# A selective scan beside gated experts: another order of the prologue, and another last step

## What was changed

- The first six chunks (four before) run on batch 0 first, so the ring of weight buffers has six places.
- Batch 1 is normalised on ScalarE instead of GpSimd. Its turning, projection and routing move from before step 3 into steps 2 to 6, its delta and `u` into steps 5, 8 and 9. GpSimd's `drive(1)` now comes ahead of `weigh(0)`, and TensorE's first down products come after step 3's projections.
- A few small operations of VectorE are written in other forms or moved to ScalarE (the sign of A); `route` is cut into `compare` and `choose`, with `silu(0)` between them.
- In the last step the gate product comes before the up product. GpSimd multiplies the gated part by the gates, and VectorE multiplies that by the up product straight from PSUM. The last addition waits for half of the last down product, and the last store goes out from ScalarE's queue.

```diff
 FIRST_B = 9
-WS = 4
...
-FFN = [(m, b) for b in range(NB) for m in range(4)] + [(m, b) for m in range(4, CHUNKS) for b in range(NB)]
+WS = 6
...
+FFN = [(m, b) for b in range(NB) for m in range(WS)] + [(m, b) for m in range(WS, CHUNKS) for b in range(NB)]
 NF = len(FFN)
...
         TURNED = (G, ACC + 2)
-        PROJ = (DA, ACC)
+        PROJ = (DA, ACC + 3)
         Z = (ACC, ACC + 2)
...
             def store(b):
-                for k in range(2):
+                for k in range(2 - b):
                     t = slice(TB * b + 2 * k, TB * b + 2 * k + 2)
...
-            def normalise(b):
-                pool.wait_ge(nm_ready, b + 1)
-                for t in range(TB * b, TB * b + TB):
-                    pool.tensor_scalar(xn[:, t, :], xt[:, t, :], mv[:, t, 0:1], rs[:, t:t + 1],
-                                       ALU.subtract, ALU.mult).then_inc(xn_pool, 1)
...
             def weigh(k):
...
+            def weigh_last(k):
+                m, b = FFN[k]
+                pool.wait_ge(ag_ready, k + 1)
+                pool.wait_ge(hid_ready, k - 1)
+                pool.tensor_tensor(qs[:, k % 2, :], ag[:, k % 2, :], cb[:, pattern(m), b, :], ALU.mult)\
+                    .then_inc(up_gate, 1)
...
             def skip_mul(i):
...
                 low_w(m)
-            normalise(1)
             drive_first()
             replicate(0)
-            weigh(0)
-            hidden(0)
             drive(1)
-            weigh(1)
-            hidden(1)
-            low_w(3)
+            for k in range(RAW):
+                weigh(k)
+                hidden(k)
+                low_w(3 + k)
             for k in range(RAW, NF):
...
                     drive(s + 1)
-                for m in range(4, CHUNKS):
+                for m in range(5, CHUNKS):
                     if first_k(m) - 2 == k:
                         low_w(m)
-                if k == 3:
+                if k == 6:
                     replicate(1)
-                hidden(k)
+                if k < NF - 1:
+                    hidden(k)
+                else:
+                    weigh_last(k)
                 if k >= 8 and k % 2 == 0 and k < 24:
...
-            def normalise():
-                act.wait_ge(nm_ready, 1)
-                for t in range(2, TB):
+            def normalise(lo, hi):
+                act.wait_ge(nm_ready, lo // TB + 1)
+                for t in range(lo, hi):
                     act.activation(xn[:, t, :], xt[:, t, :], ACT.Identity, bias=nm[:, t:t + 1], scale=rs[:, t:t + 1])\
...
             root(0)
-            normalise()
+            normalise(2, TB)
             high_w(0)
...
             act.activation(A[:, :], A[:, :], ACT.Exp).then_inc(A_exp, 1)
+            act.wait_ge(A_exp, 1)
+            act.activation(A[:, :], A[:, :], ACT.Copy, scale=-1.0).then_inc(A_ready, 1)
             high_w(1)
...
             tanh(0)
+            raw_up(1)
             decay(0, 1)
-            turned_x(1)
-            raw_up(1)
-            high_x(1)
+            normalise(TB, TB + 2)
             tanh(1)
+            normalise(TB + 2, NT)
+            high_w(3)
+            high_w(4)
             gates(0)
-            high_w(3)
             for k in range(RAW, NF):
...
                     decay(s + 1, 0)
-                for m in range(4, CHUNKS):
+                for m in range(5, CHUNKS):
                     if first_k(m) - 2 == k:
...
                 tanh(k)
-                if k == 4:
+                if k == 2:
+                    turned_x(1)
+                    high_x(1)
+                if k == 6:
                     gates(1)
...
                     decay(s + 1, 1)
-                if k == 2:
+                if k == NF - 1:
+                    act.wait_ge(y_final, 2 * NB)
+                    act.dma_start(out.rearrange("(t p) d -> p t d", p=P)[:, NT - 2:, :], xt[:, NT - 2:, :])\
+                       .then_inc(stored, 16)
+                if k == 4:
                     router_exp(1)
...
                 link(dve.tensor_tensor(rt[:, t], rt[:, t], ve[:, t], ALU.mult))
-                link(dve.tensor_scalar(rt[:, t], rt[:, t], -0.5, 1.5, ALU.mult, ALU.add))
-                link(dve.tensor_tensor(rs[:, t], rs[:, t], rt[:, t], ALU.mult))
+                link(dve.scalar_tensor_tensor(rt[:, t], rt[:, t], -0.5, rs[:, t], ALU.mult, ALU.mult))
+                link(dve.scalar_tensor_tensor(rs[:, t], rs[:, t], 1.5, rt[:, t], ALU.mult, ALU.add))
                 dve.scalar_tensor_tensor(nm[:, t], mv[:, t, 0], -1.0, rs[:, t], ALU.mult, ALU.mult)\
...
                 small = ps[:, PROJ[b], :].rearrange("p (t c) -> p t c", t=TB)[:, :, ROW_G:ROW_B]
+                dve.tensor_scalar(lg[:, t, E], small[:, :, E], -1.0, 80.0, ALU.mult, ALU.min)
                 dve.tensor_copy(sm[:, t, :], small).then_inc(sm_copied, 1)
...
                 link(dve.tensor_reduce(rmx[:, t], sm[:, t, 0:E], AX.X, ALU.max))
-                dve.tensor_tensor(lg[:, t, 0:E], sm[:, t, 0:E], rmx[:, t, None].to_broadcast([P, TB, E]), ALU.subtract)
-                dve.tensor_scalar(lg[:, t, E], sm[:, t, E], -1.0, 80.0, ALU.mult, ALU.min).then_inc(lg_ready, 1)
...
-            def route(b):
+                dve.tensor_tensor(lg[:, t, 0:E], sm[:, t, 0:E], rmx[:, t, None].to_broadcast([P, TB, E]),
+                                  ALU.subtract).then_inc(lg_ready, 1)
...
+            def compare(b):
                 t = tiles(b)
...
                 dve.tensor_reduce(rsum[:, t, 0], eg[:, t, 0:E], AX.X, ALU.add)
-                link(dve.tensor_scalar(rsum[:, t, 1], eg[:, t, E], 1.0, None, ALU.add))
-                link(dve.reciprocal(rsum[:, t, :], rsum[:, t, :]))
-                dve.tensor_copy(gate[:, t, 0], rsum[:, t, 1])
+                link(dve.scalar_tensor_tensor(rsum[:, t, 1], eg[:, t, E], 1.0, eg[:, t, E], ALU.add, ALU.max))
+                link(dve.reciprocal(rsum[:, t, 0], rsum[:, t, 0]))
+                dve.reciprocal(gate[:, t, 0], rsum[:, t, 1])
                 link(dve.tensor_tensor(pr[:, t, :], eg[:, t, 0:E], rsum[:, t, 0:1].to_broadcast([P, TB, E]),
...
                 link(dve.tensor_tensor(ties[:, :, :, :], other, own, ALU.is_equal))
...
+            def choose(b):
+                t = tiles(b)
                 link(dve.tensor_tensor(ties[:, :, :, :], ties[:, :, :, :],
...
+            def hidden_last(k):
+                dve.wait_ge(u_done, k + 1)
+                dve.wait_ge(up_gate, 1)
+                dve.wait_ge(down_done, k - 1)
+                dve.tensor_tensor(hid[:, k % 2, :], ps[:, U, :], qs[:, k % 2, :], ALU.mult).then_inc(hid_ready, 1)
...
             def finish(b):
...
                 dve.wait_ge(y_done, N * (b + 1))
-                dve.wait_ge(down_done, max(k for k in range(NF) if FFN[k][1] == b) + 1)
+                last = max(k for k in range(NF) if FFN[k][1] == b)
                 for k in range(2):
+                    if last == NF - 1 and k == 0:
+                        dve.wait_ge(down_half, 1)
+                    else:
+                        dve.wait_ge(down_done, last + 1)
                     t = slice(TB * b + 2 * k, TB * b + 2 * k + 2)
...
             roots(1)
-            dve.wait_ge(A_exp, 1)
-            dve.tensor_scalar(A[:, :], A[:, :], -1.0, None, ALU.mult).then_inc(A_ready, 1)
             logits(0)
...
                 make_u(0, kc)
-            route(0)
+            compare(0)
             silu(0)
-            turned_x(1)
+            choose(0)
+            silu(1)
             for k in range(RAW, NF):
...
                 weigh_h(s, 0)
-                if k == 2:
-                    silu(1)
-                    copy_proj(1)
                 scan(s, 1)
                 weigh_h(s, 1)
+                if k < NF - 1:
+                    weigh_up(k)
+                    silu(k)
+                else:
+                    silu(k)
+                    hidden_last(k)
                 if k == 2:
-                    logits(1)
+                    turned_x(1)
+                if k == 3:
                     for kc in range(KC):
                         low_x(1, kc)
-                if k == 3:
-                    route(1)
-                weigh_up(k)
-                silu(k)
-                if k == 3:
+                if k == 4:
+                    copy_proj(1)
+                    logits(1)
+                if k == 5:
+                    compare(1)
+                    choose(1)
                     for kc in range(KC):
                         make_delta(1, kc)
-                if k in (6, 7):
-                    make_u(1, k - 6)
+                if k in (8, 9):
+                    make_u(1, k - 8)
             for b in range(NB):
...
                     if b:
-                        pe.wait_ge(xn_pool, j + 1)
+                        pe.wait_ge(xn_act, j + 3)
                     elif j < 2:
...
                 if b:
-                    pe.wait_ge(delta_ready, KC)
+                    pe.wait_ge(xl_ready, KC * NB)
                 for kc in range(KC):
...
```

(46 more changed lines are left out.)

## The computation

```python
x = L0_attn_x                                     # (2, 512, 256)
xn = layernorm(x)
# selective scan over the 512 positions, state of 16 per channel
x_dbl = xn @ W_xproj.T                            # 64 (delta) + 16 (B) + 16 (C)
delta = softplus(x_dbl[..., :64] @ W_dt.T + b_dt) # (2, 512, 256)
h[l] = exp(delta[l] * A) * h[l-1] + delta[l] * B[l] * xn[l]
y = sum over the state of h * C, + D * xn
# gated experts: 8 of width 176, the best 2 by softmax, and a shared one of width 704
moe = sum over the chosen e of probs[e] * (silu(xn @ Wg[e]) * (xn @ Wu[e])) @ Wd[e]
shared = sigmoid(xn @ Wsg) * ((silu(xn @ Sg) * (xn @ Su)) @ Sd)
out = x + y + moe + shared                        # float32
```

## Where the time went without the edit

| | before |
|---|---|
| median of 3 runs | 223.91 us (223.67 to 224.48) |
| profiled execution, its own time | 224.14 us |
| span in the profile | 221.9 us |
| TensorE busy | 203.6 us, 92% |
| VectorE busy | 191.3 us, 86% |
| GpSimd busy | 164.9 us, 74% |
| ScalarE busy | 91.5 us, 41% |

### Profiler output for the unedited kernel

The page is one execution under the profiler, slowest core; times in us unless marked ns, Lnnn a source line. Parts: engine busy times, 40 slices in busy tenths (PEclk is TensorE's granted clock), DMA queues, the critical chain, the costliest instruction groups (busy, mean ns, idle before and its releaser), DMA issues.

```text
span 221.9 us, 3068 instructions
## 1 busy us (share of the span) xinstructions
PE 203.6 (92%) x1014; PEld 164.9 (74%) x1014; DVE 191.3 (86%) x277; ACT 91.5 (41%) x149; POOL 164.9 (74%) x116
## 2 busy tenths in 40 slices
PE   7695869698799899999999999999999999999992
PEld 3243546587688688888888888888888888888871
DVE  2899845899997999999999998999999999999963
ACT  2698317921533353443434343434343434343310
POOL 4249805968667799999999999998896969696520
PEclk9998599999999999999999999999999999999999
DMA  6919003120215447171725344544526164310005
GB/s 199 337 58 251 0 11 95 50 73 22 95 51 173 123 164 252 24 240 49 211 73 190 107 153 109 154 122 139 172 93 192 68 192 133 113 62 3 0 0 189
DMA packets 14589, 26.31 MB, mean 119 GB/s; under 512 B 1645, under 2 KB 4142, under 8 KB 14574
## 3 DMA queue, kind: packets, MB, share of 16 engines
q1 hardware_dynamic: 14302, 25.86, 38.0%
q10 hardware_dynamic: 272, 0.26, 0.3%
HBM read 24.93 MB, written 1.18 MB: 118 GB/s over the span
## 4 chain that ended last, share of the span: by engine, by line
PE 71%; DVE 14%; issue 5%; POOL 4%; DMA 3%; ACT 1%; POOLq 1%; DVEq 0%; SPq 0%
PE ps L732 35%; PE ps L760 22%; PE ps L769 11%; DVE ps L596 4%; PE ps L700 2%; POOL xn L321 2%; DMA xt<-x 1%; DMA w_r<-w 1%; POOL bx L309 1%; DVE hc L605 1%; DVE gate L579 1%; PE ps L691 1%; DVE stats L514 1%; DVE proj L551 1%; DVE rt L530 1%
## 5 line engine op out<-in xcount | busy, mean ns | idle before, releaser
L596 DVE TENSOR_TENSOR_SCAN ps<-ps,bx 128x512 f32<-128x512 f32 x64 | 78.3, 1223 | 1.0 <-POOL bx L309 1.0
L309 POOL TENSOR_TENSOR bx<-u,bb 128x1024 f32<-128x1024 f32 x31 | 74.4, 2400 | 0.0
L441 ACT ACTIVATE ps<-delta,A 128x512 f32<-128x512 f32 x64 | 44.1, 689 | 65.4 <-DVE hc L605 65.4
L760 PE MATMUL ps<-w_r,hid 128*128 128x256 f32 x272 | 64.6, 380 | 2.4 <-POOL hid L339 2.4
L339 POOL TENSOR_TENSOR hid<-ag,qs 128x512 f32<-128x512 f32 x34 | 44.1, 1296 | 27.5 <-DVE ag L620 27.2
L732 PE MATMUL ps<-xh,wg_h 128*128 128x512 f32 x136 | 60.5, 445 | 0.6 <-DVE qs L613 0.6
L760 PEld LDWEIGHTS ps<-w_r,hid 128*128 128x128 f32 x272 | 49.0, 190 | 9.1 <-issue 3.8
L732 PE MATMUL ps<-xh,wg_l 128*128 128x512 f32 x136 | 53.8, 396 | 0.0
L732 PE MATMUL ps<-xl,wg_h 128*128 128x512 f32 x136 | 53.5, 393 | 0.0
L605 DVE TENSOR_TENSOR hc<-ps,cc 128x512 f32<-128x512 f32 x64 | 44.2, 691 | 2.2
L452 ACT ACTIVATE th<-ps 128x512 f32<-128x512 f32 x34 | 20.3, 597 | 40.1 <-PE ps L732 40.1
(11 more groups left out here) (72 smaller groups left out, 110.6 us busy)
## 6 DMA issues: line engine op xcount, KB each, us to landing
bb<-rows SPq DMA_DIRECT2D x32, 256.0 KB, 3.9
cc<-rows SPq DMA_DIRECT2D x32, 256.0 KB, 3.7
w_r<-w SPq DMA_DIRECT2D x17, 384.0 KB, 3.1
out<-xt SPq DMA_DIRECT2D x4, 256.0 KB, 2.2
xt<-x SPq DMA_DIRECT2D x1, 512.0 KB, 5.5
xt<-x ACTq DMA_DIRECT2D x1, 256.0 KB, 3.6
xt<-x SPq DMA_DIRECT2D x1, 256.0 KB, 3.3
dsk<-dskip SPq DMA_DIRECT2D x1, 128.0 KB, 6.6
```

Source lines behind the costliest of these rows:

```text
L309: pool.tensor_tensor(bx[:, s % 2, :, :], u[:, :, tokens(b)], bs[:, None, :].to_broadcast([P, KC, L]), ALU.mult).then_inc(bx_ready, KC)
L441: act.activation(ps[:, DA + kc, :], delta[:, kc, tokens(b)], ACT.Exp, scale=A[:, kc * N + n:kc * N + n + 1]).then_inc(dA_ready, 1)
L596: dve.tensor_tensor_scan(ps[:, DA + kc, :], ps[:, DA + kc, :], bx[:, s % 2, kc, :], 0.0, ALU.mult, ALU.add).then_inc(scanned, 1)
L760: last = pe.matmul(acc(b)[:, j, :], hid[:, k % 2, j * P:(j + 1) * P], w_r[:, m % WS, 2 * KC * P:], start=first and j % 2 == 0, stop=True, ...
```

## Measured

The edit cost 5.4% of the run time.

The changed kernel is slower: 236.45 us (median of 4 runs, 233.98 to 237.09) against 223.88 us, a ratio of 1.054 (95% interval 1.046 to 1.062). The changed kernel's profiled execution took 236.35 us, with a span of 234.4 us.

The account below looks back on a forecast made before the run. TensorE was taken to bound the kernel from about 60 us on. Gains of 3.3 + 2 + 0.85 = 6.1 us, less about 0.8 us for pauses and low clock, gave 218.6 us, range 216.0 to 222.0.

Parts of the forecast that it names:

- taken off 0.8 us: Deduction from the summed gain, for TensorE's pauses near 20 and 29 us and the lower clock after such pauses: about 0.8 us.
- From about 60 us on TensorE is the bound, at 5.35 us a step.: Main stretch from about 60 us: TensorE bounds the kernel, every chunk step lasting 5.35 us with hardly a gap.
- The second drive comes at about 26 us.: Prologue: GpSimd runs the second drive right after replication, at about 26 us instead of 38.28, as ScalarE takes over normalisation.
- Step 3 starts at about 33 us, held by the low half of its weights.: TensorE's first up projection of step 3: about 33 us instead of 45.05, held by the fourth weight chunk's low half.
- A net lead of 3.3 us.: Prologue: step 3's earlier start, less some 8.8 us of work TensorE has deferred by then, leaves about 3.3 us.
- The old waits of 3.4 us shrink to 1.3 us.: Waits in steps 3 to 8 shrink from 3.4 to about 1.3 us, winning 2 us more.
- Batch 1's router loses its stalls.: Reason given for the shorter waits in steps 3 to 8: stalls like the 128x4 copy of 2.09 us go away.
- The last step wins 0.85 us.: End of kernel: one of two additions is hidden (0.64 us) and the last product starts 0.2 us sooner; 0.85 us together.
- The way it could end slower, at 226 us: Pauses halve the prologue's clock, VectorE stalls beside GpSimd in steps 2 to 9, scans fall behind: about 226 us; slower 0.05.

## Review

### Why the prediction was wrong

218.6 us was predicted (216.0 to 222.0), and 236.45 us was measured.

**The main cause.** A step is one up, gate and down product on TensorE with the scan that runs beside it, and a drive is GpSimd's product that feeds a scan. The new prologue moved batch 1's chain (projection, the small turns, which are TensorE's turns of the few columns that the router needs, logits, softplus, gates, delta) into steps 4 to 6, and the orders in which the engines meet its links don't match. VectorE asks for the logits in step 4, and TensorE turns their input in step 5: VectorE stands 5.0 us. ScalarE's softplus of batch 1 waits for those logits ahead of step 5's tanh, which comes at 67.1 us though its input was ready before 58. SyncE's save of batch 1's rows stands 35.9 us ahead of a load, and GpSimd 9.0 us behind it. Five changes of place, with no work taken away, bring the kernel from 236.45 to 223.45 us: batch 1's small turns one step sooner, its rows saved after step 4's loads, its softplus behind the tanh, and, as in the kernel before, the first down product ahead of step 3 and batch 0's gates ahead of step 2's gate product. The ring of six weight buffers, the normalisation on ScalarE and the rewritten small operations are all still in that kernel, so the loss isn't theirs. The largest two: the small turns made one step sooner give 4.0 us by themselves, and the softplus put behind the tanh 3.5 us more once the turns and the rows were in place. The rows saved later give 2.5 us on top of the turns (232.44 to 229.99), and the last two changes 3.1 us together. The Trainium skill ("Perfetto Trace Analysis", section "Tensor Engine Instruction (MATMUL, LD_WEIGHTS)") says that ScalarE, VectorE and GpSimd are strictly first in, first out. The trace agrees: the tanh waits 9 us behind work that it has nothing to do with.

**What the pauses cost on top.** TensorE's granted clock was at 0.50 (1.2 GHz) from 65 to 70 us, right after a stretch of 5 us with 1.3 us of work. A down product of 8 matmuls then took 3.62 us instead of 1.89. Of the 12.5 us by which the span grew, 7.7 us are TensorE's longer busy time for the same number of matmuls, 5.9 of them between the starts of steps 5 and 7. The prediction had taken off 0.8 us for this. Where the clock falls differs between the profiled executions: from 23.4 to 30 us it was 0.54 in the changed kernel, and 0.76 and 1.00 in two kernels with the same order of TensorE up to there, which began step 3 at 35.3 and 34.8 us instead of 36.7. So up to 1.9 us of the difference between two of these profiled executions may be that, and not an edit.

**Step by step.**

- *From about 60 us on TensorE is the bound, at 5.35 us a step.* Right, but from 89 us on: the steps there take 5.34 to 5.37 us, but for two of 5.52.
- *The second drive comes at about 26 us.* Right: 26.6 us.
- *Step 3 starts at about 33 us, held by the low half of its weights.* It was held by them, but started at 36.7 us. Those low weights stand behind two GpSimd operations that need batch 0's gates, which were ready for copying only at 32.0 us. One reason is the low clock of 23.5 to 29 us: with the clock at 1.00 there and the same order, step 3 started at 34.8 us. The other is the order: with the gates turned before step 2's gate product, and the clock at 1.00 too, it started at 32.8 us.
- *A net lead of 3.3 us.* It was 0.5 us at step 5, since step 3 came only 8.3 us sooner (36.71 against 45.05) and not 12: step 5 starts 58.84 - 54.74 = 4.1 us sooner, less 3.6 us of batch 1's products that the kernel before had made by then.
- *The old waits of 3.4 us shrink to 1.3 us.* This is the step that failed. From the start of step 5 to that of step 7 the kernel before took 10.7 us and the changed one 28.5; without the 3.6 us of moved products that is a loss of 14.2 us. Of these, 8.3 us are waits of TensorE for VectorE (2.5 and 1.2 us for the scans of step 5, 3.2 for batch 1's delta, 0.7 twice for the scans of step 6), and 5.9 us are matmuls at the low clock. The prediction adds up durations for each engine, but doesn't ask, for each wait in the new order, in which step the other engine signals. The measured terms do add up: 0.5 us of lead, 14.2 us lost, and 1.2 us won from step 7 to the end make the 12.5 us by which the span grew.
- *Batch 1's router loses its stalls.* The copy of 2.09 us is gone, but other operations stall in its place, beside GpSimd's: the comparison took 2.53 us, a product 0.89 and the subtraction ahead of the logits 1.62, against 0.42, 0.18 and 0.19 in the kernel before.
- *The last step wins 0.85 us.* Right: alone it won 1.0 us.
- *The way it could end slower, at 226 us*, named pauses with a low clock, and scans that fall behind in steps 2 to 9 because VectorE stalls beside GpSimd. The place and the low clock were right, the stalls as the cause were not: the kernel with five changes of place keeps such stalls, 2.56 us for that comparison, and takes 223.45 us. And 226 us is 1% above the time before, where 5% was lost.

**What stays open.** With all five places mended the rebuilt prologue is worth as much as the old one (223.45 against 223.19 us with the same last step), no more. Whether the longer start on batch 0 or the rewritten small operations gain anything by themselves wasn't tried.

### What to carry to other kernels

When work moves in a kernel of hand-ordered engines, write down for each wait in which step the waiter stands and in which step the signal is given; where the signal comes in a later step, everything behind the waiter stands too, DMA queues included. Two waits that end together hide each other: without the more conspicuous one (9 us of GpSimd behind the save of the rows) the scan behind both came 1.8 us sooner, without the other (VectorE's 5 us for the small turns) no sooner, and without either 4.8 us sooner; the kernel won 1.4, 4.0 and 6.5 us. A lead won early counts only if no later wait swallows it. And a pause of TensorE can cost twice: in steps 5 and 6 it stood for 8.3 us and lost 5.9 us more to the low clock that followed.

### What the hardware showed

VectorE's comparison of 128x256 elements, with both inputs in SBUF, takes 0.42 us by itself and took 2.53 us when GpSimd's drive had started 0.13 us earlier: it ended at 72.35 us, 0.28 us after the drive. A product of 128x32 took 0.89 us beside GpSimd's hidden product, against 0.18 us in the kernel before; it ended at 69.78 us, 0.05 us after that product of GpSimd's. The Trainium skill ("SBUF — State Buffer", section "Who interferes with whom") says that a VectorE instruction with two SBUF inputs contends with a GpSimd instruction that reads SBUF, and calls the contention an exclusive lock. The trace agrees for these two.

Another form can spare an operation the stall, but the next one may then have it. In the kernel before, the 128x4 copy of the gates took 2.09 us beside a drive. The change writes it as a reciprocal with one input, and that took 0.18 us beside GpSimd's hidden product (68.46 to 69.73 us); the product of 128x32 behind it, which hadn't stalled before, now waited for GpSimd instead. A reciprocal of 128x8 in the kernel before took 0.20 us beside a drive. The lines of the changed kernel:

```profile
68.80 0.18 DVE L593 RECIPROCAL gate<-rsum 128x4 f32<-128x4 f32 x1
68.89 0.89 DVE L594 TENSOR_TENSOR pr<-eg,rsum 128x32 f32<-128x32 f32 x1
```
